# Third group's counts, positions and row lists moved one unit ahead, and weights of whole tiles asked for ahead

## The edit

The third group's logits stay in unit 29, and the choice of the expert (VectorE) and its exponential (ScalarE) follow in the same unit. The third group's counts are taken by matmul in unit 30 ahead of the turning of probabilities, with two new semaphores (`counted`, `counts_taken`). Coefficients and positions move from the end of unit 31 to unit 30, the early counts too, the early experts to the first half of unit 31. GpSimd issues two of the four list transfers between the normalisings of units 30 and 31, and two behind them. TensorE computes tile (0, 0)'s hidden layer in two halves, the second behind unit 30's weighing, and half of tile (0, 1)'s outputs ahead of turning the next tile's rows. The sync engine asks for both weights of tile (0, 1) before its rows, and for the second weights of tile (1, 1) behind that tile's rows.

```diff
--- before.py
+++ after.py
@@ -314,6 +314,8 @@
         ex_ready = sem("ex_ready")
         onehot_ready = sem("onehot_ready")
         placed = sem("placed")
+        counted = sem("counted")
+        counts_taken = sem("counts_taken")
         first_ready = sem("first_ready")
         early_ready = sem("early_ready")
         tables_ready = sem("tables_ready")
@@ -352,7 +354,7 @@
         UNITS = NG * HP
         FIRST_SIDE = (0, 1, 2, 3, NULL_SCORES, None, NULL_OUT, None)
         SIDE = (0, 1, 2, 3, NULL_SCORES, TURN_H2, LOGITS, COUNTS)
-        LAST_SIDE = (None, None, None, None, TURN_H2, LOGITS, COUNTS, None)
+        LAST_SIDE = (None, None, None, None, TURN_H2, LOGITS, None, None)
 
         def side_of(n):
             g, hp = divmod(n, HP)
@@ -516,22 +518,21 @@
             rows(0, 0, reused=False)
             sp.wait_ge(early_ready, 1)
             sp.wait_ge(proj_k, UNITS)
-            e = expert_of(0, 1)
-            first_weights(e, 0, 1, reused=False)
+            weights(0, 1, reused=False)
             sp.wait_ge(early_ready, 2)
-            sp.wait_ge(listed, 16 * GT * (NG - 1))
             for j in range(1, NB):
-                rows(0, j, reused=False)
-            second_weights(e, 0, 1, reused=False)
+                rows(0, j, reused=False, listed_rows=16 * GT * (NG - 1))
             for j in range(2, NB):
                 weights(0, j, reused=False)
             rows(1, 0)
             weights(1, 0)
 
             sp.wait_ge(tables_ready, 1)
-            weights(1, 1)
+            e = expert_of(1, 1)
+            first_weights(e, 1, 1)
             sp.wait_ge(tables_ready, 2)
             rows(1, 1, listed_rows=16 * B)
+            second_weights(e, 1, 1)
             with sp.Fori(1, NU // NB - 1) as i:
                 for ahead, j in ((0, 2), (0, 3), (1, 0), (1, 1)):
                     rows(i + ahead, j)
@@ -637,13 +638,13 @@
                                              ALU.subtract, ALU.mult)
                 ins.then_inc(xn_ready, 1)
 
-            def list_rows(last):
+            def list_rows(last, first_b=0, last_b=GT):
 
                 pool.wait_ge(placed, last + 1)
                 if last == 0:
                     pool.wait_ge(filled, 16 * (E + 1))
                 pool.sem_inc(waited, 1)
-                for b in range(GT):
+                for b in range(first_b, last_b):
                     pool.indirect_dma_start(
                         out=rows_list, out_offset=bass.IndirectOffsetOnAxis(ap=pos_i[:, b:b + 1], axis=0),
                         in_=stage[:, b, :], in_offset=None).then_inc(listed, 16)
@@ -676,6 +677,8 @@
                     power(rstd_a, avar_ready, apow_done, g)
                 if hp == 4 and 0 < g < NG - 1:
                     power(rstd_h, hvar_ready, hpow_done, g)
+                if n == UNITS - 2:
+                    list_rows(NG - 2, 0, GT // 2)
 
             def send(i, j):
 
@@ -687,7 +690,7 @@
                     in_=y_sb[j], in_offset=None, bounds_check=B * P - 1, oob_is_err=False).then_inc(sent[j], 16)
 
 
-            list_rows(NG - 2)
+            list_rows(NG - 2, GT // 2, GT)
             power(rstd_a, avar_ready, apow_done, NG)
             send(0, 0)
             power(rstd_h, hvar_ready, hpow_done, NG)
@@ -758,6 +761,8 @@
                     pe.wait_ge(wq_low, 4)
                 if n > 1:
                     pe.wait_ge(side_free, sides_before(n - 1))
+                if n == UNITS - 1:
+                    pe.wait_ge(counts_taken, 1)
                 for i, (w, t) in enumerate(PARTS):
                     for k in range(KD):
                         ins = pe.matmul(ps_a[:, :], wq_split[:, w, k, hp * P:(hp + 1) * P],
@@ -1028,6 +1033,10 @@
                     add_out(n - 2)
                 if n >= 2 and (n - 1) % HP == 0:
                     add_null(n // HP - 1)
+                if n == UNITS - 2:
+                    pe.wait_ge(side_free, sides_before(n))
+                    pe.wait_ge(onehot_ready, NG - 1)
+                    router_counts().then_inc(counted, 1)
                 if n >= 1:
                     turn_probs(n - 1)
                 if n + 1 < UNITS:
@@ -1035,7 +1044,7 @@
                     project_q(n + 1)
                     project_k(n + 1)
                 if n + 1 == UNITS:
-                    hidden(0, 0)
+                    hidden(0, 0, 0, FC // 2)
                 if n >= 1:
                     weigh(n - 1)
                 tall_side(n)
@@ -1059,6 +1068,7 @@
                 if n % HP == 0 and n > 0:
                     turn_null(n // HP - 1)
 
+            hidden(0, 0, FC // 2, FC)
             turn_probs(UNITS - 1)
             add_out(UNITS - 2)
             weigh(UNITS - 1)
@@ -1070,8 +1080,9 @@
             turn_next(0, 0)
             pe.wait_ge(acc_free, NG)
             hidden(0, 1)
+            outputs(0, 1, 0, FC // 2)
             turn_next(0, 1)
-            outputs(0, 1)
+            outputs(0, 1, FC // 2, FC)
             hidden(0, 2)
             turn_next(0, 2)
             pe.wait_ge(h2_ready, NG)
@@ -1087,7 +1098,7 @@
             hidden(0, 3, 0, 1)
             pe.wait_ge(side_free, LATE_TASKS + 2)
             pe.wait_ge(onehot_ready, NG)
-            router_counts().then_inc(side_ps, 1)
+            router_counts().then_inc(counted, 1)
             hidden(0, 3, 1, FC)
             outputs(0, 3, 0, FC // 2)
             turn_next(0, 3)
@@ -1249,6 +1260,8 @@
                         take_tall(ps_d, 1)
                     take_v(unit)
                 side(n)
+                if n == UNITS - 3:
+                    router_exp(NG - 1)
                 if n % HP == 0 and n > 0:
                     take_null(n // HP - 1)
             def tile(i, j, first=0, last=FC):
@@ -1568,11 +1581,11 @@
                 dve.wait_ge(h2_turned, NG)
                 dve.tensor_copy(h2T[:, 1, :], ps_d[:, :]).then_inc(h2_second, 1)
 
-            def take_counts(tasks):
-                dve.wait_ge(side_ps, tasks + 1)
+            def take_counts(done, count, free):
+                dve.wait_ge(done, count)
                 dve.tensor_copy(ranks[:, :, :].rearrange("p t e -> p (t e)"), ps_a[:, 0:GT * E])
                 link(dve.tensor_copy(runs[:, :, 1:1 + GT], ps_a[:, GT * E:2 * GT * E].rearrange("p (e t) -> p e t", e=E)))
-                dve.sem_inc(side_free, 1)
+                dve.sem_inc(free, 1)
 
             def take_attention(g):
 
@@ -1587,6 +1600,8 @@
                     low_kv(wv_raw, wv_split, 0, wv_high, wv_low)
                 if g > 0 and hp == 1:
                     take_attention(g - 1)
+                if n == UNITS - 2:
+                    take_counts(counted, 1, counts_taken)
 
             def after_first_denominator(n):
                 g, hp = divmod(n, HP)
@@ -1616,7 +1631,10 @@
                     if hp == 5:
                         label_rows(g - 1)
                     if hp == 6:
-                        choose_expert()
+                        coefficients(g - 1)
+                        positions()
+                    if hp == 7:
+                        early_experts()
 
             def after_keys(n):
                 g, hp = divmod(n, HP)
@@ -1641,6 +1659,7 @@
                         sum_variances()
                 if g == NG - 1 and hp == 6:
                     norm_rows(0, 0)
+                    early_counts()
 
             def after_side(n):
                 g, hp = divmod(n, HP)
@@ -1656,6 +1675,8 @@
                         sum_variances()
                     if hp == 4:
                         take_b1(0, 0)
+                    if hp == 5:
+                        choose_expert()
 
             def side(n):
                 g, hp = divmod(n, HP)
@@ -1684,7 +1705,7 @@
                 elif kind == LOGITS:
                     take_logits(sides_before(n))
                 elif kind == COUNTS:
-                    take_counts(sides_before(n))
+                    take_counts(side_ps, sides_before(n) + 1, side_free)
 
             def norm_rows(i, j):
 
@@ -1781,14 +1802,8 @@
                 after_keys(n)
                 denominator(n, 1)
                 null_probs(n)
-                if n == UNITS - 1:
-                    coefficients(NG - 2)
-                    positions()
-                    early_counts()
                 if n >= 1:
                     oT_low(n - 1)
-                if n == UNITS - 1:
-                    early_experts()
                 for unit in v_units(n):
                     if unit in V_BY_DVE:
                         take_v(unit)
@@ -1848,7 +1863,7 @@
             take_logits(LATE_TASKS + 1)
             choose_expert()
             coefficients(last)
-            take_counts(LATE_TASKS + 2)
+            take_counts(counted, 2, counts_taken)
             positions()
             late_experts()
             finish(0, 2)
```

## What the kernel has to compute

```python
# x: (16, 128, 256), context: (16, 128, 192); 16 heads of 64; all float32
x = x + tanh(g_xattn) * attention(layernorm(x), context)   # Wq, Wkv, Wout, null_kv, layer_norm inside and behind
# mixture of experts, E = 8, F = 1024
logits = layernorm(x).reshape(2048, 256) @ Wr
expert = argmax(softmax(logits)); p_max = max(softmax(logits))
h = gelu(xn @ W1[expert] + b1[expert])
x = x + tanh(g_ffn) * p_max * (h @ W2[expert] + b2[expert])
```

## Baseline

| what | value |
|---|---|
| median of 3 runs | 487.71 us |
| profiled execution: time, span | 485.27 us, 483.5 us |
| TensorE matmul busy | 461.3 us, 95% of the span |
| VectorE busy | 310.3 us, 64% |
| ScalarE busy | 229.3 us, 47% |
| GpSimd busy | 149.4 us, 31% |
| chain that ended last | PE 79%, DVE 8%, DMA 5%, ACT 3%, issue 2%, POOL 2% |
| granted TensorE clock, mean | 0.996 |

### Its profile

The page is one execution under the profiler, slowest core; times in us unless marked ns, Lnnn a source line. Parts: engine busy times, 40 slices in busy tenths (PEclk is TensorE's granted clock), DMA queues, the critical chain, the costliest instruction groups (busy, mean ns, idle before and its releaser), DMA issues.

```text
span 483.5 us, 10602 instructions
## 1 busy us (share of the span) xinstructions
PE 461.3 (95%) x3657; PEld 394.0 (81%) x3657; DVE 310.3 (64%) x891; ACT 229.3 (47%) x859; POOL 149.4 (31%) x163
## 2 busy tenths in 40 slices
PE   6999999999999999999999999996998999999994
PEld 6577888788888888888887887875797999999994
DVE  3788876667898686899589897877562222222221
ACT  2566655555655565565555565631442223223221
POOL 3576432135413227523125332241141101101101
PEclk9999999999999999999999999999999999999998
DMA  8933878767000001000001032046998999999960
GB/s 243 297 100 114 252 249 288 248 212 232 2 2 1 1 1 46 1 1 2 1 1 46 1 126 72 2 131 187 383 312 287 356 378 365 356 331 334 344 219 19
DMA packets 62468, 79.13 MB, mean 164 GB/s; under 512 B 6154, under 2 KB 54733, under 8 KB 62416
## 3 DMA queue, kind: packets, MB, share of 16 engines
q1 hardware_dynamic: 60592, 74.19, 47.0%
q0 software_dynamic: 1728, 4.23, 2.3%
q10 hardware_dynamic: 96, 0.04, 0.0%
HBM read 55.99 MB, written 22.99 MB: 163 GB/s over the span
## 4 chain that ended last, share of the span: by engine, by line
PE 79%; DVE 8%; DMA 5%; ACT 3%; issue 2%; POOL 2%; SPq 1%; POOLq 0%; DVEq 0%
PE ps_acc L838 10%; PE ps_a L763 8%; PE ps_b L773 6%; PE ps_d L749 6%; PE ps_acc L981 6%; PE ps_s L981 6%; PE ps_b L991 6%; PE ps_c L991 6%; PE ps_c L870 5%; PE ps_s L816 5%; PE ps_b L857 3%; PE ps_c L857 3%; DMA rows_list<-stage,pos_i 2%; DMA w_sb<-in_L_ffn_W_dram 2%; PE ps_s L809 2%
## 5 line engine op out<-in xcount | busy, mean ns | idle before, releaser
L654 POOL TENSOR_TENSOR probs<-probs,recip 128x512 f32<-128x512 f32 x64 | 67.5, 1055 | 178.8 <-DVE recip L1750 178.7
L1173 ACT ACTIVATE probs<-ps_s,nmax 128x128 f32<-128x128 f32 x256 | 90.3, 365 | 59.8 <-DVE nmax L1736 59.8
L838 PE MATMUL ps_acc<-wout_split,oT 128*128 128x256 f32 x384 | 54.3, 291 | 1.2 <-DVE oT L1770 1.0
L1727 DVE TENSOR_REDUCE rowmax<-ps_s 128x4 f32<-128x512 f32 x64 | 44.0, 687 | 16.2 <-PE ps_s L816 14.0
L684 POOL DMA_INDIRECT out_dram<-y_sb,xs_sb x20 | 20.0, 1000 | 107.6 <-DVE y_sb L1815 107.3
L763 PE MATMUL ps_a<-x_split,wq_split 128*128 128x512 f32 x192 | 52.1, 407 | 0.5 <-DVE x_split L1329 0.5
L1173 ACT ACTIVATION_READ_ACCUMULATOR probs<-ps_s,nmax 128x1 f32 x256 | 52.3, 204 | 0.0
L838 PEld LDWEIGHTS ps_acc<-wout_split,oT 128*128 128x128 f32 x384 | 47.7, 190 | 5.4 <-DVE oT L1770 2.2
L1261 ACT ACTIVATE hT<-ps_acc,b_cur 128x128 f32<-128x128 f32 x80 | 22.7, 369 | 54.0 <-PE ps_acc L981 49.3
L1261 ACT ACTIVATE hT<-ps_s,b_cur 128x128 f32<-128x128 f32 x72 | 20.6, 368 | 47.4 <-PE ps_s L981 42.7
L749 PE MATMUL ps_d<-ctx_split,wk_split 128*128 128x512 f32 x160 | 41.7, 391 | 0.4 <-DVE wk_split L1360 0.4
(11 more groups left out here) (248 smaller groups left out, 788.5 us busy)
## 6 DMA issues: line engine op xcount, KB each, us to landing
w_sb<-in_L_ffn_W_dram SPq DMA_DIRECT2D x40, 1024.0 KB, 8.2
rows_list<-filling SPq DMA_DIRECT2D x8, 2210.0 KB, 9.7
xs_sb<-rows_list SPq DMA_DIRECT2D x21, 130.0 KB, 5.1
b_sb<-in_L_ffn_b_dram SPq DMA_DIRECT2D x20, 128.0 KB, 9.2
x_sb<-in_x_dram SPq DMA_DIRECT2D x4, 512.0 KB, 6.3
ctx_sb<-in_ctx_dram SPq DMA_DIRECT2D x4, 384.0 KB, 4.0
wq_raw<-in_L_xattn_Wq_dram SPq DMA_DIRECT2D x2, 512.0 KB, 6.5
wout_raw<-in_L_xattn_Wout_dram SPq DMA_DIRECT2D x1, 1024.0 KB, 10.5
```

The costliest lines, as they stand in the source:

```text
L654: pool.tensor_tensor(part, part, over(recip[:, half, :], 2, P), ALU.mult).then_inc(probs_ready, 1)
L838: ins = pe.matmul(ps_acc[:, b * D:(b + 1) * D], oT[:, o, b * P:(b + 1) * P], wout_split[:, w, hp, :], start=(hp == 0 and b % 2 == 0 and i ...
L1173: ins = act.activation(probs[n % 2][:, half * GT + b, :], ps_s[:, half * GP + b * P:half * GP + (b + 1) * P], ACT.Exp, bias=nmax[:, half, ...
L1727: dve.tensor_reduce(rowmax[:, half, :], ps_s[:, half * 512:(half + 1) * 512].rearrange("p (j n) -> p j n", n=P), AX_X, ALU.max).then_inc(r ...
```

## On the chip

The edit saved 1.2% of the run time.

The changed kernel takes 480.29 us (median of 4 runs, 479.99 to 481.52); beside them the kernel before took 486.94 us (4 runs, 484.38 to 488.95). The ratio is 0.9877, 95% interval 0.9833 to 0.9922: faster by 1.2%, between 0.8% and 1.7%. The medians lie 6.65 us apart; by the ratio, which is not the ratio of these medians, the gain is 6.0 us, between 3.8 and 8.1 us.

A forecast was written before the change was run, and what follows sets the result against it. TensorE's own stream was taken as the bound, its few gaps being late transfers or late VectorE results. Gains of 4.3 + 0.7 us less 0.6 us gave 4.4 us, 487.7 to 483.3 us, between 479.5 and 486.8.

The forecast's parts named there:

- the row wait hangs on the third group's listing and would keep 0.3 us: TensorE's 2.1 us wait for the second tile's normalised rows: last listing issued some 3 us sooner, 0.3 us may stay.
- the listing would suffer from 2 MB of weights beside it: Third group's list transfers share the queues with 2 MB of weights, which may keep 0.3 us of the row wait.
- all of 0.9, 0.4 and 0.9 us go: First expert tiles: the previous tile's output wait (0.9 us) and late weight waits (0.4 and 0.9 us) are all removed.
- the last group's list, with less traffic, would take 0.7 us off the second row wait: Tile 5's second weights asked for behind its rows: less traffic beside the last listing, 0.7 of 1.6 us saved.
- VectorE's load in unit 30 would cost 0.3 us net: Expert choice before unit 30's maxima, positions before the key copy: last scores about 1 us later, 0.3 us lost net.

## Afterwards

### Why the prediction was right, and where its steps missed

The forecast was faster by 4.4 us, to 483.3 us, within 479.5 to 486.8; measured was 6.65 us faster by the medians, 480.29 us, near the lower end. The forecast gave the larger chance, 0.49, to a change of under 1%; what came, faster by over 1%, had 0.44.

Main cause. TensorE idles less between attention and the experts, because the third group's choice, counts, positions and list come a unit sooner and TensorE's work is cut in halves that cover the rest. The stretch from the last key projection to tile (1, 1) is 5.2 us shorter, 58.0 instead of 63.2 us. By terms: waits at the end of unit 31 for the attention output and the turned probabilities 0.69 + 0.48 to 0, first row wait 2.08 to 0.54, output wait 0.89 to 0, weight waits 0.40 + 0.93 to 0, second row wait 1.62 to 1.36, key wait 0.41 to 1.26: together 4.3 us. Of the other 0.9 us, 0.6 us lies between the hidden layers of tiles (0, 1) and (0, 2): they start 7.32 us apart instead of 10.16, which is 2.84 us less, and the three waits closed there are 2.22 us. Without a wait a group of matmuls starts some 0.16 us before the recorded end of the group ahead of it (332.80 against 332.96 us), so a closed gap was worth a little more than its length. The rest was not resolved.

With the old order of requests put back the kernel still took 480.86 us, and its stretch was 59.3 us; with the new order alone in the old kernel it took 484.55 us. So the earlier router and list with the halves carry most of the gain, 3.9 of 5.2 us in the traces, and the requests overlap with them. With the two early list transfers put back behind the last normalisings it took 482.65 us. No run put the halves back alone, so what they and the earlier router are worth apart is not shown.

- That the row wait hangs on the third group's listing and would keep 0.3 us: it kept 0.54, and in part by luck. The list landed only 1.22 us sooner, which alone would have left about 1.6 us. The other 1.02 us came from a step that the forecast does not name: the sync engine now reads the rows' place before it waits for the list, and its request comes 0.16 us behind the landing instead of 1.18.
- That the listing would suffer from 2 MB of weights beside it: right, and larger than reckoned. It took 6.40 us with them and 3.59 us with 1 MB, where 0.3 us of delay was counted; of 3.1 us of earlier issue 1.2 us remained. The Trainium skill, "DMA: Bandwidth & Descriptors", section "Queues, rings and completion order", says that a DMA engine takes turns between its queues packet by packet. The traces agree as far as they go: the list, on GpSimd's queue, slows beside the sync engine's weights but isn't held back until they end (it landed at 325.2 us, the second of the two weight transfers, asked for before it, at 325.7 us).
- That all of 0.9, 0.4 and 0.9 us go: right.
- That the last group's list, with less traffic, would take 0.7 us off the second row wait: this step failed. The list did land sooner (about 4.6 us from the last issue to the request of the rows, against 6.72), but the wait fell only from 1.62 to 1.36 us. VectorE's program adds tile (1, 0)'s output ahead of those rows. With that order turned, the wait for the normalised rows went to nothing, and half of it came back as a wait for their copy. The new order of requests was still worth 1.0 us there: in the changed kernel with the old order this wait was 2.37 us, since TensorE arrives sooner while the list takes 6.50 us. The four traced kernels that have the new requests and VectorE's old order all stop at 1.36 us.
- That VectorE's load in unit 30 would cost 0.3 us net: mis-sized. The key wait grew by 0.85 us, as thought, and the counts cost 0.3 us ahead of the stretch, but the end of unit 31 gave back 1.17 us, so that about nothing was lost. Putting the positions behind the key copy made it worse (482.99 us), since the attention output came 2.0 us late instead.
- Missing altogether: TensorE's clock. Behind row waits the granted clock fell to its lower level in several executions, and the matmuls behind them ran 1.6 to 3 us longer. The kernel before had two long row waits (2.1 and 1.6 us), the changed one has one of over 1 us. Filling most of the old kernel's two waits with throwaway matmuls, with no row sooner, made it faster by a ratio of 0.9955 (0.9921 to 0.9989), 1.6 us by the medians.

The terms of the forecast and the waits in the traces agree in their sum (4.4 and 4.3 us) with misses both ways. What the forecast was short of by the medians, 2.25 us, is then in part the 0.9 us that no wait shows (less the 0.3 us lost ahead of the stretch) and in part, most likely, the clock. How much of the 6.65 us the clock is was not measured directly. Two estimates: 1.6 us, from the filled waits; or 0.7 us, from executions at like clock (the eight of the kernel before at mean clocks of 0.995 and more have a median of 486.0 us, the three of the changed kernel at 0.997 took 480.0 to 480.5 us). Both are of the size of the spread of the medians of before (486.68 to 487.71 us), and the forecast's 4.4 us itself lies inside the interval of the measured ratio, 3.8 to 8.1 us.

The Trainium skill, "TensorE: Matmul & The Clock Gate", section "Part 1: The HAM clock gate", says that the engine runs at 1.2 or 2.4 GHz by how busy it was of late, and that the same kernel varies in this from run to run. The traces agree: the clock was 1.00 or 0.50 wherever a stretch held no step between them, it fell after a row wait in five of the profiled executions and stayed up in others of the same length (the kernel before: waits of 2.08 and 1.62 us, clock 1.00).

### What to carry to other kernels

Where two stages meet and every gap has another owner, list the gaps with the producer that ends each, and ask of each what stands next behind it: a transfer that lands 2 us sooner is worth nothing past the point where the consumer's own program order ends the wait. Put a wait for a transfer directly ahead of the request that needs it, and what can be done without it in front: that was 1.0 us here. Count a gap on TensorE of some 2 us as more than its length, since the clock may fall behind it, and look at the scatter of the times, with the clock of each execution beside them, as well as at one trace and a median. Two improvements that shorten the same hand-over do not add up.

### What the runs showed of the hardware that was not expected

- Waits of 1.4 to 3.0 us were followed by the lower clock: the hidden layer of 32 matmuls took 5.46 us in the changed kernel, 5.37 us in the old kernel with the new requests, 6.04 us with all list transfers behind the last normalisings, 6.75 us with the old requests put back and 5.42 us with the positions behind the key copy, against 3.8 us at full clock. One kernel so falls into two groups of times: with the old requests put back six executions took 480.4 to 480.9 us at mean clocks of 0.996 to 0.999, and four took 483.2 to 484.8 us at 0.990 to 0.993.
- A small VectorE operation that fell beside GpSimd's normalising took as long as it did. In unit 31 of the changed kernel:

```profile
314.02 0.14 DVE L1508 TENSOR_TENSOR_SCAN ends<-ones_e,tiles_n 128x8 f32<-128x8 f32 x1
314.20 1.07 DVE L1509 TENSOR_TENSOR has<-ends,iota_s 128x32 f32<-128x32 f32 x1
```

```profile
314.19 1.03 POOL L655 TENSOR_TENSOR probs<-probs,recip 128x512 f32<-128x512 f32 x1 [1.07 <-DVE recip L1771]
```

The same comparison took 0.19 us before, at 318.68 us, where GpSimd was not normalising. The Trainium skill, "SBUF — State Buffer", section "SBUF: two separate sides", says that VectorE and GpSimd lock one pair of ports against each other for a whole instruction; the 1.07 us beside GpSimd's 1.03 us agree. It does not hold for every operation: a reciprocal beside the normalising of 305.25 us took its usual 0.18 us.
- Scattered list writes are sensitive to bulk traffic beside them: in all eight traces a list's last transfer took 3.6 to 4.8 us with at most 1 MB of weights asked for beside it and 6.0 to 7.4 us with 2 MB.
